# Weights of the second FFN layer's experts spread over the partitions by DMA, and zero products on TensorE moved and added, in a two-layer macaron block on eight cores

## The edit

The 32 weighings of the second layer take their weights from DMA: the routing leaves the weights in float32 (no split in three), TensorE transposes them, ScalarE copies them to SBUF (`comb_t`, in the memory of `bc`), one DMA stores them in DRAM (`rt_d`), and a DMA for each pair reads an expert's row into all 128 partitions (`fetch`). The first layer keeps its products. Six groups of five zero products (`late`) stand between the fifth and the sixth call, where one group stood at the very start. The exponentials that give the decay rates of the mamba stand earlier in the same step. PLAN is another table; of its lines only the prep of the sixth call and the zero products are shown.

```diff
-WARM_STEPS, LATE_WARM_STEPS, WARM_PRODUCTS = 20, 1, 5
+WARM_STEPS, LATE_WARM_STEPS, WARM_PRODUCTS = 20, 6, 5
...
-        "late_warm": (0,),
+    "late_warm": (661, 666, 671, 672, 679, 680,),
...
-        "prep5": (674, 678, 680, 682, 683, 685, 686, 693, 689, 695, 700, 702),
+    "prep5": (668, 674, 676, 678, 681, 683, 684, 691, 687, 693, 698, 700, 701,),
...
@@ -161,8 +117,8 @@
 
 def prep_steps(call):
     layer, span = CALLS[call]
-    return norm_steps(span) + [Step(k, span=span, layer=layer, call=call)
-                               for k in ("rt_a", "rt_b", "rt_c")]
+    kinds = ("rt_a", "rt_b", "rt_c") + ("rt_d",) * fetches(layer)
+    return norm_steps(span) + [Step(k, span=span, layer=layer, call=call) for k in kinds]
 
 
 def mamba_steps(span):
...
-    side["spread"] = [Step("spread", span=CALLS[c][1], call=c, layer=CALLS[c][0], k=k, b=b)
+    side["spread"] = [Step("fetch" if fetches(CALLS[c][0]) else "spread", span=CALLS[c][1], call=c, layer=CALLS[c][0], k=k, b=b)
                       for b, (c, k) in enumerate(all_pairs()) if spread_blocks(CALLS[c][0], k)]
     return side
 
 
 def all_pairs():
     return [(c, k) for c, (layer, _) in enumerate(CALLS) for k in PAIR_ORDER[layer]]
+
+
+def fetches(layer):
+
+    return layer == 1
 
...
-        if kind == "spread":
-            spread_pairs.append(s.b)
-            s.buf = s.no % SPREAD_RING
-            s.freed = scaled[spread_pairs[s.no - SPREAD_RING]] if s.no >= SPREAD_RING else None
-            uses[s.b] = s.buf, s.no + 1
+        if kind in ("spread", "fetch"):
+            at = uses[s.b]
+            s.buf = at % SPREAD_RING
+            s.freed = scaled[spread_pairs[at - SPREAD_RING]] if at >= SPREAD_RING else None
+            assert kind == "fetch" or s.no + 1 == spread_nos[s.b]
+        if kind == "rt_d":
...
+        comb_t = bc[0:EXPERTS, :, :]
...
+
+        def spread_wait(e, s):
+
+            if s.fetch_no:
+                e.wait_ge(fetched[s.buf], 16 * s.fetch_no)
+            else:
+                e.wait_ge(spread_full, s.spread_no)
 
...
+                elif s.kind == "rt_d":
+                    sp.wait_ge(comb_copied, s.prep + 1)
+                    sp.dma_start(comb_dram[s.no], comb_t[:, s.no % 2, :]).then_inc(comb_stored, 16)
+                elif s.kind == "fetch":
+
+                    sp.wait_ge(comb_stored, 16 * (s.stored + 1))
+                    if s.freed:
+                        by_pool, count = s.freed
+                        sp.wait_ge(cb_pool if by_pool else cb_dve, count)
+                    sp.dma_start(spread_w[:, s.buf, 0, :], comb_dram[s.stored, s.k].partition_broadcast(P)) \
+                        .then_inc(fetched[s.buf], 16)
...
-                            ins = nc.tensor.matmul(
-                                misc[0:PARTS * 32, tiles[t]],
-                                comb3[:, t, :, :].rearrange("p a e -> p (a e)"), ident_bf[:, :],
-                                start=True, stop=True)
+                            if fetches(s.layer):
+                                ins = nc.tensor.transpose(misc[0:EXPERTS, tiles[t]], comb[:, t, :], ident)
+                            else:
+                                ins = nc.tensor.matmul(
+                                    misc[0:PARTS * 32, tiles[t]],
+                                    comb3[:, t, :, :].rearrange("p a e -> p (a e)"), ident_bf[:, :],
+                                    start=True, stop=True)
...
-                    nc.scalar.activation(comb3_t[:, s.no % 2, :], misc[0:PARTS * 32, 0:W], ACT.Copy) \
-                        .then_inc(comb_copied, 1)
+                    if fetches(s.layer):
+                        act.wait_ge(bc_stored, 16 * SPANS)
+                        if s.stored >= 2:
+                            act.wait_ge(comb_stored, 16 * (s.stored - 1))
+                        nc.scalar.activation(comb_t[:, s.stored % 2, :], misc[0:EXPERTS, 0:W], ACT.Copy) \
+                            .then_inc(comb_copied, 1)
+                    else:
+                        nc.scalar.activation(comb3_t[:, s.no % 2, :], misc[0:PARTS * 32, 0:W], ACT.Copy) \
+                            .then_inc(comb_copied, 1)
...
+                        act.wait_ge(small_loaded, 16 * len(small))
+                        nc.scalar.activation(a_exp[:, :, :], a_log, ACT.Exp).then_inc(a_ready, 1)
+                        act.wait_ge(a_ready, 1)
+                        nc.scalar.activation(a_neg[:, :, :], a_exp[:, :, :], ACT.Copy, scale=-1.0) \
+                            .then_inc(a_ready, 1)
...
-                    if s.span == 0:
-                        nc.scalar.activation(a_exp[:, :, :], a_log, ACT.Exp).then_inc(a_ready, 1)
                     act.wait_ge(exp_ready, s.span + 1)
                     nc.scalar.activation(dt_log, dt_log, ACT.Ln, bias=1.0).then_inc(log_ready, 1)
-                    if s.span == 0:
-                        act.wait_ge(a_ready, 1)
-                        nc.scalar.activation(a_neg[:, :, :], a_exp[:, :, :], ACT.Copy, scale=-1.0) \
-                            .then_inc(a_ready, 1)
...
-                    tt(comb[:, :, :], hot[:, :, 0, :], hot[:, :, 1, :], ALU.add).then_inc(dve_chain, 1)
-                    dve.wait_ge(dve_chain, count.up())
-                    if s.no == 0:
-                        dve.wait_ge(zeroed, 2)
-                    hi, mid, lo = (comb3[:, :, j, 0:EXPERTS] for j in range(PARTS))
-                    nc.vector.tensor_copy(hi, comb[:, :, :]).then_inc(dve_chain, 1)
-                    dve.wait_ge(dve_chain, count.up())
-                    tt(comb_rest[:, :, :], comb[:, :, :], hi, ALU.subtract).then_inc(dve_chain, 1)
-                    dve.wait_ge(dve_chain, count.up())
-                    nc.vector.tensor_copy(mid, comb_rest[:, :, :]).then_inc(dve_chain, 1)
-                    dve.wait_ge(dve_chain, count.up())
-                    tt(lo, comb_rest[:, :, :], mid, ALU.subtract).then_inc(comb_ready, 1)
+                    if s.no:
+
+                        dve.wait_ge(comb_copied, s.no)
+                    summed = tt(comb[:, :, :], hot[:, :, 0, :], hot[:, :, 1, :], ALU.add)
+                    if fetches(s.layer):
+                        summed.then_inc(comb_ready, 1)
+                    else:
+                        summed.then_inc(dve_chain, 1)
+                        dve.wait_ge(dve_chain, count.up())
+                        if s.no == 0:
+                            dve.wait_ge(zeroed, 2)
+                        hi, mid, lo = (comb3[:, :, j, 0:EXPERTS] for j in range(PARTS))
+                        nc.vector.tensor_copy(hi, comb[:, :, :]).then_inc(dve_chain, 1)
+                        dve.wait_ge(dve_chain, count.up())
+                        tt(comb_rest[:, :, :], comb[:, :, :], hi, ALU.subtract).then_inc(dve_chain, 1)
+                        dve.wait_ge(dve_chain, count.up())
+                        nc.vector.tensor_copy(mid, comb_rest[:, :, :]).then_inc(dve_chain, 1)
+                        dve.wait_ge(dve_chain, count.up())
+                        tt(lo, comb_rest[:, :, :], mid, ALU.subtract).then_inc(comb_ready, 1)
                 elif k == "cb" and not s.by_pool:
                     v = val[:, s.b % VAL_RING, :, :]
                     dve.wait_ge(act_done, s.b + 1)
-                    dve.wait_ge(spread_full, s.spread_no)
+                    spread_wait(dve, s)
                     tt(v, v, spread_of(s), ALU.mult).then_inc(cb_dve, 1)
```

More of the change, by code:

```diff
@@ L63 @@
 XT_SETS = 4
-WARM_STEPS, LATE_WARM_STEPS, WARM_PRODUCTS = 20, 1, 5
+WARM_STEPS, LATE_WARM_STEPS, WARM_PRODUCTS = 20, 6, 5
 PLAN = {
[29 rows of a table removed]
[L98 to L103, removed]
-        "late_warm": (0,),
-        "spread": (58, 61, 65, 70, 75, 77, 79, 83, 87, 90, 100, 103, 106, 109, 110, 113, 122, 124,
[6 rows of a table removed]
-        "pairs": (26, 35, 29, 41, 64, 76, 39, 44, 50, 66, 74, 80, 43, 48, 68, 82, 86, 97, 62, 67,
[20 rows of a table removed]
[14 rows of a table added]
+    "split": (15, 10, 13, 19, 16, 18, 26, 21, 23, 47, 34, 44, 51, 39, 46, 64, 48, 60, 80, 70, 75, 186, 79, 122, 278, 82, 107, 315, 124, 166, 322, 142, 197, 325, 145, 201, 259, 277, 341, 355, 379, 381, 516, 519, 518, 569,),
+    "setup": (112, 157, 482, 491, 492, 582, 585,),
+    "warm": (0, 1, 3, 6, 8, 11, 14, 17, 22, 38, 43, 204, 212, 213, 217, 218, 223, 224, 227, 229,),
+    "late_warm": (661, 666, 671, 672, 679, 680,),
+    "spread": (56, 58, 62, 65, 71, 74, 81, 84, 88, 91, 97, 99, 108, 110, 119, 121, 125, 127, 147, 149, 152, 155, 184, 188, 418, 421, 424, 426, 439, 441, 444, 446, 450, 453, 458, 461, 539, 542, 545, 546, 562, 570, 581, 586, 596, 598, 602, 606, 610, 612, 630, 632, 638, 640, 648, 652, 706, 707, 710, 711, 725, 731, 735, 743, 792, 794, 796, 799, 816, 825, 829, 838, 886, 889, 893, 895, 905, 909, 913, 917,),
```

(40 more changed lines are left out.)

## The program it belongs to

```python
def ffn0(x):                       # 8 experts of hidden size 192, top 2
    w, idx = top_k(x @ Wr, 2); comb = sum(softmax(w)[:, :, None] * one_hot(idx, 8), 1)
    return einsum('nec,ne->nc', einsum('neh,ehc->nec', silu(x @ W1) * (x @ W3), W2), comb)
def ffn1(x):                       # 8 routed experts and one shared, hidden size 256, top 2
    shared = (silu(x @ sw1) * (x @ sw3)) @ sw2
    cw = sum(one_hot(sel, 8) * softmax(top 2 of x @ router_w.T + bias), 1)
    return einsum('te,teh,ehd->td', cw, silu(x @ w1) * (x @ w3), w2) + shared
x = x + 0.5 * ffn0(layernorm(x))
x = x + mamba(layernorm(x))        # 256 channels, 16 states, a scan over time
x = x + 0.5 * ffn0(layernorm(x))
x = x + 0.5 * ffn1(layernorm(x))
x = x + fourier_attention(layernorm(x))   # unit spectra of q, k, v; cumulative sum
x = x + 0.5 * ffn1(layernorm(x))
```

## Where the time went without the edit

| | |
|---|---|
| median of 3 runs | 260.55 us (259.7 to 262.67) |
| profiled execution, its own time | 262.62 us |
| its span on the slowest core | 260.8 us |
| TensorE busy / VectorE / ScalarE / GpSimd | 91% / 68% / 56% / 56% |
| mean granted TensorE clock of the cores | 0.961 to 0.978 |
| chain that ended last | PE 61%, ACT 13%, DVE 10%, DMA 6% |

### Its profile

The page is one execution under the profiler, slowest core; times in us unless marked ns, Lnnn a source line. Parts: engine busy times, 40 slices in busy tenths (PEclk is TensorE's granted clock), DMA queues, the critical chain, the costliest instruction groups (busy, mean ns, idle before and its releaser), DMA issues.

```text
span 260.8 us, 4618 instructions; the slowest of 8 cores (255.7 to 260.8 us)
## 1 busy us (share of the span) xinstructions
PE 238.6 (91%) x1457; PEld 197.4 (76%) x1457; DVE 178.2 (68%) x457; ACT 147.3 (56%) x315; POOL 146.5 (56%) x131
## 2 busy tenths in 40 slices
PE   8969999978987688999999999986999999999995
PEld 6958889865734248576569999966999998889993
DVE  2877257799958978999966474555795664956231
ACT  1574568986899758779452526427334349315340
POOL 2116663878896967598812934734145537451572
PEclk9998999999997987999999999997799999999999
DMA  5989100376464414151000000000000000000001
GB/s 129 266 262 292 52 4 0 134 261 122 113 188 120 152 54 90 33 160 43 3 0 3 0 0 3 0 0 4 0 0 4 1 0 3 0 4 0 0 0 43
DMA packets 9656, 16.57 MB, mean 64 GB/s; under 512 B 1304, under 2 KB 3104, under 8 KB 9504
## 3 DMA queue, kind: packets, MB, share of 16 engines
q1 hardware_dynamic: 9632, 16.27, 22.1%
HBM read 15.94 MB, written 0.33 MB: 62 GB/s over the span
## 4 chain that ended last, share of the span: by engine, by line
PE 61%; ACT 13%; DVE 10%; DMA 6%; issue 6%; POOL 2%; ACTq 0%; DVEq 0%; POOLq 0%
PE y L859 17%; PE flow L772 10%; PE flow L773 9%; PE flow L774 9%; PE misc L831 4%; DVE decay L1323 3%; DMA stage<-split_dram 3%; ACT decay L1142 3%; ACT L1003 3%; DMA bc_sb<-bc_dram 3%; PE m_c L940 2%; PE m_c L788 2%; ACT spread_w L1033 1%; DVE scan L1336 1%; PE misc L957 1%
## 5 line engine op out<-in xcount | busy, mean ns | idle before, releaser
L1429 POOL TENSOR_TENSOR val<-val,spread_w 128x512 f32<-128x512 f32 x56 | 70.8, 1281 | 72.7 <-DVE val L1253 45.4
L772 PE MATMUL flow<-xt_hi,w_hi 128*128 128x256 f32 x240 | 77.3, 322 | 2.1 <-DVE xt_lo L1194 1.2
L773 PE MATMUL flow<-xt_lo,w_hi 128*128 128x256 f32 x240 | 69.6, 290 | 0.0
L774 PE MATMUL flow<-xt_hi,w_lo 128*128 128x256 f32 x240 | 69.5, 289 | 0.0
L859 PE MATMUL y<-val,w_down 128*128 128x256 f32 x240 | 59.7, 382 | 0.0
L1253 DVE TENSOR_TENSOR val<-val,flow 128x512 f32<-128x512 f32 x56 | 37.7, 684 | 24.4 <-PE flow L774 19.6
L772 PEld LDWEIGHTS flow<-xt_hi,w_hi 128*128 128x128 f32 x240 | 48.0, 200 | 5.7 <-DVE xt_lo L1194 2.7
L773 PEld LDWEIGHTS flow<-xt_lo,w_hi 128*128 128x128 f32 x240 | 47.8, 199 | 0.5 <-issue 0.2
L774 PEld LDWEIGHTS flow<-xt_hi,w_lo 128*128 128x128 f32 x240 | 47.6, 198 | 0.0
L859 PEld LDWEIGHTS y<-val,w_down 128*128 128x128 f32 x240 | 42.2, 191 | 5.9 <-POOL val L1429 1.0
L1033 ACT ACTIVATE spread_w<-misc 128x256 f32<-128x256 f32 (+1 forms) x56 | 26.6, 474 | 33.2 <-PE misc L831 33.0
(11 more groups left out here) (159 smaller groups left out, 309.7 us busy)
## 6 DMA issues: line engine op xcount, KB each, us to landing
bc_sb<-bc_dram SPq DMA_DIRECT2D x32, 256.0 KB, 4.4
stage<-split_dram SPq DMA_DIRECT2D x15, 256.0 KB, 7.0
w_down<-down_dram SPq DMA_DIRECT2D x1, 1152.0 KB, 8.4
w_down<-down_dram SPq DMA_DIRECT2D x1, 768.0 KB, 8.6
sel<-sel_dram SPq DMA_DIRECT2D x1, 288.0 KB, 6.6
proj<-proj_dram SPq DMA_DIRECT2D x1, 257.5 KB, 4.0
x<-x_dram SPq DMA_DIRECT2D x2, 128.0 KB, 3.2
out_dram<-x SPq DMA_DIRECT2D x2, 128.0 KB, 2.1
```

Source lines behind the costliest of these rows:

```text
L772: nc.tensor.matmul(out, w[0], xs[0], start=True, stop=False)
L773: nc.tensor.matmul(out, w[0], xs[1], start=False, stop=False)
L774: return nc.tensor.matmul(out, w[1], xs[0], start=False, stop=True)
L1429: tt(v, v, spread_of(s), ALU.mult).then_inc(cb_pool, 1)
```

## Expected

TensorE was taken to bound the kernel from about 130 us to the end, except in one hole. Sum: 260.6 - 3.8 (products) - 2.5 (clock) + 1.0 (late weights) = 255.3 us, range 251.0 to 259.5.

## Timing with the edit

New time over old: 0.9931, so faster.

| | before | after |
|---|---|---|
| median of 20 runs | 262.11 us | 260.51 us |
| ratio of after to before | | 0.9931, 95% interval 0.9911 to 0.9952 |
| span of the profiled execution, slowest core | 260.8 us | 260.5 us |
| TensorE / VectorE / ScalarE / GpSimd busy there | 91 / 68 / 56 / 56% | 92 / 67 / 53 / 57% |

The change makes the kernel faster by 0.7%, some 1.8 us, where 5.3 us were forecast. Each ratio is taken over the fast executions of both kernels, without those in which one die had a lower clock; the medians are over all executions. The forecast started from 260.6 us, the median of three runs; the 20 runs here put the kernel before at 262.1 us.

What follows compares the result with a forecast made beforehand.

Steps and rivals of the forecast that it cites:

- the clock: Hole between fifth and sixth call: zero products keep the full clock behind it, 2.5 us less, counted of about 3.5.
- What bounds the stage: From about 130 us to the end TensorE sets the time, except in the hole between fifth and sixth call.
- The 32 products: Second layer: one spreading product removed per routed pair, each slot worth 0.12 us, 3.8 us less in all.
- The lateness of the weights: Each call's first weighing up to 6 us behind the routing, four buffers hiding later ones; 1 us more.
- strongest rival: Late broadcasts make TensorE wait 2 to 3 us in each of four calls; about 264 us; slower by over 1%: 0.07.

## Afterwards

### Why the prediction was wrong

The kernel became faster by 0.7%, 1.8 us, where 2%, 5.3 us, was forecast. The main cause is that weights that come by DMA come late to the first weighing of each call, and that the new order of work, which keeps TensorE from waiting for them, makes it wait in other places (holes): with the DMA and the new order, but without the zero products, the kernel was 0.9 us faster than before, where the forecast had 3.8 - 1.0 = 2.8 us for this part. The second cause is the clock, which gave back 0.9 us where 2.5 us was forecast.

1. **What bounds the stage: right.** From 125.5 to 253 us TensorE is idle under 5 us on core 0, before and after, and every term below acts through it.

2. **The 32 products, forecast at 32 x 0.12 = 3.8 us: right, as far as the rows tell.** In front of a product up the next product starts only 0.04 us behind the spreading product, but the slot is not shorter there: the product behind it then takes more. Two places in the timeline of before on its slowest core, the first with a spreading product and the second without:

```profile
240.37 1.03 PE L859 MATMUL y<-val,w_down 128*128 128x256 f32 x4
241.23 0.27 PE L831 MATMUL misc<-comb_t,sel 96*128 96x256 bf16 x1
241.27 0.36 PE L772 MATMUL flow<-xt_hi,w_hi 128*128 128x256 f32 x1
241.47 0.28 PE L773 MATMUL flow<-xt_lo,w_hi 128*128 128x256 f32 x1
```

```profile
201.66 1.03 PE L859 MATMUL y<-val,w_down 128*128 128x256 f32 x4
202.34 0.47 PE L772 MATMUL flow<-xt_hi,w_hi 128*128 128x256 f32 x1
202.65 0.28 PE L773 MATMUL flow<-xt_lo,w_hi 128*128 128x256 f32 x1
```

   From the first row of each to the last it is 1.10 us with the spreading product and 0.99 us without, 0.11 us for the product. With the DMA put into the order of work of the kernel before (the old order) and rows broadcast that were in DRAM long before, so that no weight is late, the kernel took 259.42 us, 0.9896 of before: 0.0104 x 261.8 = 2.7 us less, by the interval 1.3 to 4.1 us. That holds the 3.8 us, and the run doesn't show whether all of it reaches the end.

3. **The clock, forecast at 2.5 us: a step that failed, by its size.** The forecast took the time at the lower clock on the slowest core, 6.9 us, halved it, and took off 1 us for the zero products. The six groups of zero products do hold the clock: from 171 to 186 us the granted clock on core 0 was 0.91 and 0.86 before and 1.00 after. But with these six groups (the fill) alone added to the kernel before, the time was 0.9963 of before, 1.0 us less; taken out of the changed kernel it cost 0.9 us. Two things were missed. The stretch at the lower clock differs by core: with the fill the work from the hole to the next norm got shorter by 0.3 us on three cores and by 1.5 to 1.9 us on five. And TensorE was not the only bound at the start of the sixth call. On core 0 the full clock gave back 1.5 us; then TensorE ran up against its banks and waited 0.36 us for ScalarE and 0.23 us for VectorE, where at half clock it had arrived late enough not to wait, and 0.3 us was left. The zero products themselves did no harm: on core 0 the small steps in the hole followed one another as before. The Trainium skill, "TensorE: Matmul & The Clock Gate", section "What's actually happening", says that the clock gate follows how busy the array has been; the trace agrees, with 0.50 behind a mostly idle hole and 1.00 behind a filled one.

4. **The lateness of the weights, forecast at 1 us: the other step that failed, and the one that was wrong in kind.** The forecast saw that the weights come later, and took four buffers and a queue with little else to do as enough. Buffers help the later weighings of a call; the first has only the routing ahead of it. With the DMA in the old order the kernel took 269.36 us, 1.03 of before, and TensorE stood 8.3 us before products down. With the same broadcasts, only not behind the routing, it took 0.9896. The lateness, with the lower clock that its waits bring, is thus worth (1.03 - 0.9896) x 261.8 = 10.6 us in the old order. The forecast had named this outcome as its strongest rival, TensorE waiting 2 to 3 us in each of the four calls, and given it little weight; it is what happens when the order is left as it was. The chain is a copy, a store that has to land, a broadcast that has to land: in the last call on core 0 the sum of the weights ends at 231.20 us and the first weighing starts at 237.66 us, 6.5 us later. Before, these were 232.68 and 236.91 us, 4.2 us. After, in the timeline of core 0:

```profile
231.03 0.17 DVE L1238 TENSOR_TENSOR comb<-hot 128x16 f32<-128x16 f32 x1
...
232.56 0.28 SPq L735 DMA_DIRECT2D comb_dram<-bc  x1
233.87 0.80 SPq L742 DMA_DIRECT2D spread_w<-comb_dram  x2
...
237.66 1.30 POOL L1440 TENSOR_TENSOR val<-val,spread_w 128x512 f32<-128x512 f32 x1 [7.96 <-DMA spread_w<-comb_dram]
```

   The broadcast that waits for the 8 KB store is issued 1.3 us behind it, and the broadcasts of 128 KB landed 3.1 us behind their issue on core 0 (median): two landings, one behind the other. The Trainium skill, "DMA: Bandwidth & Descriptors", section "Anatomy of one DMA — SWDGE (gpsimd) path", puts a fixed cost of about 2 us on each DMA of the GpSimd path, most of it the wait for the receipt of the write. The DMAs here are SyncE's, and the one that carries little, the store, took less than that.

5. **The new order, not costed at all in the forecast.** It is what makes the DMA pay. With the DMA and the new order but no fill the kernel took 0.9964 of before, against 1.03 in the old order: 8.8 us of the 10.6 are recovered. The rest, (0.9964 - 0.9896) x 261.8 = 1.8 us, is left as holes in other places. On core 0:

```profile
205.79 0.50 PE L806 MATMUL misc<-const,xn 128*128 128x128 f32 x2 [0.42 <-DVE xn L1191]
...
207.31 0.41 PE L767 MATMUL misc<-wf_hi,xt_hi 128*128 128x384 f32 x1 [1.02 <-DVE xt_lo L1198]
```

   These two holes, 1.44 us together, stay when the weights are made early in the new order (259.48 us, 0.9928) and when the fill is taken out of it, and they are absent in the old order with the fill and with early weights. So they belong to the order and not to a wait for the DMA. That the norm was moved forward, ahead of its inputs, is read from the table and was not tried. Of the other holes after, the wait of 0.37 us for ScalarE stands with the fill in the old order too, and the 0.58 us for `kv` is absent without the fill: these go with the restored clock.

The shares -2.7 us for the DMA with early weights, +1.8 us for the new order and -0.9 us for the fill add up to the measured -1.8 us, but that proves nothing: each is the difference of two neighbouring runs on the way from before to after, so they must add up. A second look comes from the profiled executions that all kept the full clock. From the first product in the hole between the fifth and the sixth call to the last transposition of a call's result (`y_t`) it took 81.8 us in the old order with products and fill, and 80.7 us in the new order with fill and early weights. Three of the four calls lie there, with 24 of the 32 products; 24 x 0.12 = 2.9 us should be gone and 1.1 us is, so 1.8 us went into holes there too. The intervals of these ratios are 0.2 to 0.7% wide on either side, so a term read from two of them is known to between 1 and 2 us. That lateness costs 10 us in the old order is far outside that; a gain of 2.5 us from the clock is outside the interval in either order, but only just with the fill alone. Whether another order would have fewer holes with these late weights was not tried, and the run with products in the new order, 275.37 us, could not tell, as its own places made new waits.

### To carry to other kernels

Before moving a small product off the busy engine to a DMA, follow one datum from where it is made to where it is first used, with the landing of each DMA on the way, and compare that with what the busy engine has to do in the meantime in its written order. Buffers hide the later ones, not the first. When a change comes with a new order, cost the order as a term of its own; and when a clock is restored in a stretch, ask which engine binds the stretch once the slow one is fast.

### What was not expected of the hardware

On the slowest core of the profiled execution after, the granted clock was neither of its two levels for the last 50 us (windows of that core):

```profile
208.00:247.00 39.00, 39.00 (x250) 36.60 (x249) 21.04 (x59) 12.05 (x20) 19.04 (x17) 0.83 0.32 52
```

Its neighbour, core 4, shows 0.81 from 212 us on; the other six cores were at 1.00. The Trainium skill, "TensorE: Matmul & The Clock Gate", section "Seeing it yourself", tells of a limiter that takes a whole die to 13/16 (0.81) of the clock when three of its cores run dense products. The level agrees with this trace, but here two cores of the die (4 and 5) had it and the other two (6 and 7) did not. What set it off was not tried. The kernels are compared above on core 0, which had the full clock, so it explains no difference between them.
